# Constant products streamed on TensorE beside the placing of edges and the sums of strips

## The edit

In each turn of the placing TensorE issues four more products of 512 bfloat16 columns between the first and the second MLP layer, of constant operands (the identity and `blk_w`, which holds the block number of each partition), into bank 0. With each strip of a plain sum it issues two more of 256 columns (the identity and `ioc`, read as bfloat16) into bank 0, behind that strip's 24 products. Nothing reads bank 0 in these stages, and the new products neither wait for a semaphore nor raise one.

```diff
-            walk(nc, pe, NQ, [(2, mlp_1), (3, mlp_2), (1, row), (1, update), (0, mlp_t), (1, look)])
+            def stream(k, s):
+                for _ in range(4):
+                    pe.matmul(psv[:, 0, :], identb[:, :], blk_w, start=True, stop=True)
+
+            walk(nc, pe, NQ, [(2, mlp_1), (2, stream), (3, mlp_2), (1, row), (1, update), (0, mlp_t), (1, look)])
...
+            def stream_on(k, s):
+                for _ in range(2):
+                    pe.matmul(psv[:, 0, 0:2 * P], identb[:, :], ioc[:, :].bitcast(BF16), start=True, stop=True)
+
             def summed(hs_no, hl):
-                walk(nc, pe, NS, [add_up(hs_no, hl, ps_sum, parts_conv, 0)])
+                walk(nc, pe, NS, [add_up(hs_no, hl, ps_sum, parts_conv, 0), (0, stream_on)])
```

## What the kernel has to compute

```python
edge_index = jnp.stack([src, dst])
h = relu(_layernorm(x)); x = x + L0(h)   # edge gate (two-layer MLP), then 4 attention layers
h = relu(_layernorm(x)); x = x + L1(h)   # two graph convolutions
h = relu(_layernorm(x)); x = x + L2(h)   # edge gate, weighted messages
h = relu(_layernorm(x)); x = x + L3(h)   # one normalised graph convolution

# the edge gate (of L0 and, with other weights, L2)
gate = silu(edge_attr @ F1W + F1b) @ F2W + F2b

# a graph convolution
agg = segment_sum(x[src], dst, num_segments=n)
out = agg @ w_rel + x @ w_root + b

# attention, per layer
score = (Q[src] * K[dst]).sum(-1) + 0.1 * (edge_attr * Q[src][:, :40]).sum(-1) + logm[dst]
alpha = exp(score - segment_max(score, src)[src]); alpha = alpha / segment_sum(alpha, src)[src]
aggi  = segment_sum(alpha[:, None] * (h[dst] @ Wm), src)
```

## Baseline

| | |
|---|---|
| median of 3 | 13944.97 us (13928.13 to 13950.4) |
| the profiled execution's own time | 13955.24 us |
| its span | 13953.5 us |
| mean granted clock of TensorE | 0.611 |
| PE (TensorE) busy | 11192.2 us, 80% |
| DVE (VectorE) busy | 12072.9 us, 87% |
| ACT (ScalarE) busy | 8513.7 us, 61% |
| POOL (GpSimd) busy | 7321.2 us, 52% |

### Its profile

One profiled execution on the slowest core, in us unless ns is written; L12 is line 12 of the kernel. 1 busy time (PEld: TensorE's weight loads), 2 busy tenths in 40 slices (PEclk: granted clock), 3 DMA queues, 4 the chain that ended last, 5 costly groups with the idle time before them and its releaser, 6 DMA issues.

```text
span 13953.5 us, 633523 instructions
## 1 busy us (share of the span) xinstructions
PE 11192.2 (80%) x194575; PEld 9516.5 (68%) x194575; DVE 12072.9 (87%) x29602; ACT 8513.7 (61%) x28744; POOL 7321.2 (52%) x9217
## 2 busy tenths in 40 slices
PE   3799999577667899799998899899996677686576
PEld 3566666357666777687777777687775666676566
DVE  8688888588998899889998899888988889799997
ACT  0466666385776788678886788768884212167630
POOL 3577777363554555365553555365551455465445
PEclk5555555559558655595557755595556678685596
DMA  9433333866995777487774777487776966589857
GB/s 375 137 84 84 84 84 84 54 193 254 285 285 220 236 190 191 121 314 191 191 191 184 250 191 190 122 316 191 193 192 203 286 187 224 158 300 282 228 204 200
DMA packets 3519408, 2773.01 MB, mean 199 GB/s; under 512 B 2341178, under 2 KB 3123129, under 8 KB 3519019
## 3 DMA queue, kind: packets, MB, share of 16 engines
q1 hardware_dynamic: 2793946, 1087.59, 31.2%
q0 software_dynamic: 236192, 860.68, 21.2%
q10 hardware_dynamic: 489008, 821.78, 16.0%
HBM read 1656.63 MB, written 1112.41 MB: 198 GB/s over the span
## 4 chain that ended last, share of the span: by engine, by line
PE 26%; DVE 25%; issue 14%; DMA 14%; ACT 10%; SPq 6%; DVEq 5%; ACTq 1%; POOL 0%; POOLq 0%
DMA chunk_layer_rows<-arena 6%; DVE arena L1895 6%; PE ps L1203 5%; PE ps L1194 4%; ACT arena L1034 4%; DVE arena L1822 3%; DMA arena<-edge_hot_b 3%; PE ps L1327 3%; PE ps L1294 3%; PE ps L1362 2%; PE ps L1186 2%; DVEq L110 2%; DVE arena L1800 2%; DMA chunk_gated<-arena 2%; DVE small L1853 1%
## 5 line engine op out<-in xcount | busy, mean ns | idle before, releaser
L1327 PE MATMUL ps<-arena 128*128 128x49 bf16 x56160 | 2587.2, 213 | 890.2 <-DVE arena L1838 436.6
L1327 PEld LDWEIGHTS ps<-arena 128*128 128x128 fp8e4 x56160 | 2328.4, 115 | 1202.6 <-issue 1191.3
L1294 PE MATMUL ps<-block_tables,arena 128*128 128x98 bf16 (+2 forms) x56160 | 2433.7, 201 | 588.8 <-DVE arena L1808 277.3
L1294 PEld LDWEIGHTS ps<-block_tables,arena 128*128 128x128 bf16 (+1 forms) x56160 | 2215.3, 99 | 807.7 <-issue 421.6
L777 POOL COPY block_tables<-arena 128x294 bf16 (+2 forms) x2340 | 1427.0, 610 | 2224.5 <-PE ps L1294 1323.7
L970 ACT ACTIVATE arena<-ps 128x392 f32<-128x392 f32 (+1 forms) x3900 | 1711.6, 480 | 1031.8 <-PE ps L1294 648.2
L761 POOL DMA_INDIRECT arena<-chunk_layer_rows,map_a x1040 | 1051.1, 1011 | 2001.6 <-ACT arena L1034 1911.8
L1034 ACT ACTIVATE arena<-arena,small 128x49 f32<-128x49 f32 x8320 | 1996.9, 323 | 104.5 <-ACT small L1026 6.0
L738 POOL DMA_INDIRECT edge_records<-arena x1563 | 1685.4, 1078 | 567.5 <-issue 330.5
L1808 DVE TENSOR_SCALAR arena<-arena,iota_row 128x1024 bf16<-128x1024 uint8 x2080 | 1566.6, 753 | 120.5 <-PE ps L1294 79.8
L1895 DVE CUSTOM_DVE_ANT_0 arena<-ps,arena 128x1024 bf16<-128x1024 f32 x1040 | 1273.1, 1224 | 321.8 <-PE ps L1362 219.2
(11 more groups left out here) (332 smaller groups left out, 20025.5 us busy)
## 6 DMA issues: line engine op xcount, KB each, us to landing
chunk_layer_rows<-arena ACTq DMA_DIRECT2D x1040, 392.0 KB, 3.3
arena<-node_hot_a SPq DMA_DIRECT2D x1820, 128.0 KB
arena<-edge_hot_a SPq DMA_DIRECT2D x1560, 128.0 KB
chunk_gated<-arena ACTq DMA_DIRECT2D x520, 324.0 KB, 2.8
arena<-edge_records SPq DMA_DIRECT2D x1040, 160.0 KB
chunk_rows<-arena ACTq DMA_DIRECT2D x780, 196.0 KB, 1.9
arena<-edge_records SPq DMA_DIRECT2D x520, 196.0 KB
arena<-edge_hot_b SPq DMA_DIRECT2D x780, 128.0 KB
```

Of the source, the lines that this page charges most:

```text
L1294: last = pe.matmul(psv[:, 2 * r + j // tpb, (j % tpb) * w:(j % tpb + 1) * w], hot[:, s, j * P:(j + 1) * P], bt4[:, s, i, 0:w], start=i == ...
L1327: last = pe.matmul(to[s % 2], he4j[:, s % 4, j, :], low_part(i, s, j), start=j == 0 and i == 0, stop=j == C8 - 1 and i == 2)
```

## Measured

Change in run time: +1.5%.

The kernel takes 14146.09 us (median of 8 runs, 14135.39 to 14171.31) against 13942.94 us for the kernel before on the same chip: 1.0151 times, interval 1.014 to 1.0162. It is slower by about 203 us. The profiled execution has a span of 14194.9 us and a mean granted clock of 0.651, against 0.611 before: the clock did rise, and the time rose with it. The mean clock of an execution does not give its time: of nine executions of the kernel before that were timed beside the experiments, two had 0.705 and took 13943.97 and 13921.94 us, where the other seven had 0.611 to 0.614 and took 13915.74 to 13948.92 us. No trace of the two was kept, so the stage in which their clock was up stays open.

What follows compares the result with a forecast made beforehand. GpSimd and TensorE were taken to bind the placing together at 5.5 us a turn, and transfers to pace the sums. Gains of 40 to 80 us and 0 to 30 us gave about 13875 us, range 13800 to 14300 us.

Steps and rivals of the forecast that it cites:

- TensorE and GpSimd bind together: Placing: both engines fill a turn of 5.5 us, so only the smaller excess of the two can be won.
- TensorE's side: Placing: TensorE is busy for 347 of 349 us at a granted clock of 0.50, so it bounds the turn.
- GpSimd's side: Placing: four scatters of 1.08 us, each followed 0.30 us later by the next, cost GpSimd 5.5 us a turn.
- Whether the clock rises: Placing: the added products lift TensorE from the lower clock; faster by over 0.2% was given a chance of 0.52.
- the 4.2 us forecast: Placing, clock up: TensorE's work shrinks to some 3.3 us plus 0.9 us for the added products, under GpSimd's 5.5 us.
- the 7.2 us forecast: Placing, clock low: TensorE's turn becomes 5.5 + 1.7 = 7.2 us.
- The 1.7 us that four products were to cost: Placing: four added products of 512 columns cost about 1.7 us a turn at the lower clock, half at the upper.
- The gain of 40 to 80 us: Placing: less VectorE waiting for TensorE and part of the longer scatter, 0.1 to 0.2 us in each of 391 turns.
- The way to the other side: Placing: uneven products leave the clock low, 391 x 1.7 = 665 us more, 14600 us; slower by over 0.2%: chance 0.35.
- The about 14000 us for half of the time: Placing: whole-kernel time forecast if the clock is up half of the time.
- The plain sums: Strips' sums: transfers set the pace, with DMA engines 82% busy; 0 to 30 us gained over 3 x 260 strips.

## Afterwards

### Why the prediction was wrong

**What bounds the placing.** The prediction said that TensorE and GpSimd bind together in a turn (the work on 4 x 128 edges) of 5.5 us, so that any lengthening of TensorE's turn is paid and most of a shortening is not. TensorE's side held. At the lower clock, turns went from 5.54 us to 7.03 us (the median of those that were low throughout), and VectorE, which waited 0.27 us in each for the rank products, waited 455 / 388 = 1.17 us on average:

```profile
L1653 DVE SCALAR_TENSOR_TENSOR arena<-ps,before 128x512 bf16<-128x512 f32 x388 | 268.3, 691 | 106.0 <-PE ps L1161 106.0
```

```profile
L1661 DVE SCALAR_TENSOR_TENSOR arena<-ps,before 128x512 bf16<-128x512 f32 x388 | 267.4, 689 | 455.2 <-PE ps L1161 455.2
```

The first line is that of the kernel before, the second that of the same instruction after. GpSimd's side held too. Before the change its scatters follow one another 0.305 us apart with 2 us of other waits in the whole stage: 4 x (1.078 + 0.305) = 5.53 us, the turn. After the change and, below it, with eight products in place of four, its rows are:

```profile
L738 POOL DMA_INDIRECT edge_records<-arena x1563 | 1812.7, 1160 | 752.5 <-issue 367.3
```

```profile
L738 POOL DMA_INDIRECT edge_records<-arena x1563 | 1754.2, 1122 | 566.9 <-issue 422.7
```

With four products GpSimd is held up for 185 us and its scatters are 127 us longer in all, which is the 310 us of the stage. Taken by groups of four scatters, worked out from the trace: in 200 of them GpSimd waits, and they take 6.87 us on average, close to TensorE's 7.03 us; in the other 189 it does not, and they take 5.77 us, its own pace, where a turn took 5.54 us before. With eight products it is never held up, in a turn of 5.71 us. So where the clock is up GpSimd bounds the stage, as the prediction said.

**Whether the clock rises: the step that failed.** The prediction took an upper clock through the placing for the likeliest case, with 4.2 us of work for TensorE in a turn. The clock was up for a quarter of the stage: 0.63 granted over it, where 0.50 is the lower level and 1.00 the upper. The two ends were sized well: 3.95 us median (4.38 us mean) with the clock up, for the 4.2 us forecast, and 7.03 us with the clock low, for the 7.2 us forecast. The share was not. Sorted by TensorE's turns, 95 turns wholly at the upper clock were shorter than before by 95 x 1.16 = 110 us, TensorE catching up with the other engines, and 257 turns with the clock low throughout or for most of it were longer by 175 x 1.54 + 82 x 1.71 = 410 us. The other 38 add 14 us, and the sum is 314 us for the 310 us of the stage.

The 1.7 us that four products were to cost at the lower clock was read off the first layer, whose three products of the same width take 1.68 us; by that, four would be 2.24 us. From one start to the next the four took 1.68 us at the lower clock and 0.87 us at the upper, so the term was of the right size, though that row does not give it.

**What a risen clock would give: a second step that failed.** The gain of 40 to 80 us was to come from shorter waits and from a part of the longer scatters. With eight products the clock was 0.94 and no gain came: the kernel took 14004.2 us, 70 us over before. The scatters did not get shorter but longer, 1.122 us on average for 1.078, and over 1563 of them that is 69 us. Four products at an upper clock throughout were not reached by any run.

**The main cause of the measured outcome.** Four products of 512 columns in each turn of the placing are executed mostly at 1.2 GHz, on an engine that bounds the stage at that clock. Alone they make the kernel 1.0194 times as long (14216.0 for 13934.1 us). That the cost hangs on the clock is shown from both sides: with eight products in place of four the clock was 0.94 in the placing, TensorE no longer held GpSimd up, and the kernel took 14004.2 us, 70 us over before; with the four spread one by one over the turn the clock stayed at 0.50 and it took 14464.8 us, 531 us over before. The plain sums gave a part of it back: with their products alone the kernel took 13891.1 us, 43 us less.

The Trainium skill, page "TensorE: Matmul & The Clock Gate", Part 1, says that the gate follows how busy the array has been lately and that half rate is the default. This case's traces agree in the two levels and in the rise after the dense burst. But busy in the sense of the profile's rows is not enough: before the change TensorE was busy for 347 of 349 us of a slice and stayed at 0.50.

**The way to the other side.** The measured 14146 us lie inside the range of 13800 to 14300 us, but on the slower side of the kernel before, where 13875 us were forecast. The prediction gave it as products that come too unevenly, with 14600 us for a clock that stays low and about 14000 us for one that is up half of the time. The sizes were near: 14465 us was measured with the clock low throughout, in a kernel without the sums' products. The about 14000 us for half of the time do not follow from the prediction's own terms: half of 391 turns at 7.2 us and half at GpSimd's 5.5 us are 332 us more, about 14275 us. The mechanism was named the wrong way round. Products spread evenly over the turn never lifted the clock, the burst lifted it for a quarter of the stage, and the burst of double length for most of it (0.94).

**The plain sums.** The prediction expected transfers to set their pace, and 0 to 30 us. The clock rose from 0.72 to 0.97 and 43 us came, by its interval 24 to 59 us, so at the upper end of that range or above it. Transfers do matter: 260 strips in 343 us are 1.32 us each, where strips without such a wait follow one another in 1.25 us (GpSimd's 0.95 us for a gather and 0.30 us before the next), and after the change TensorE still waits for the hot edges. Its timeline after the change, and below it two strips behind such a wait before the change:

```profile
11407.11 0.38 PE L1385 MATMUL ps<-iota_col,ident_bf 128*128 128x256 bf16 x2
...
11408.65 0.77 PE L1331 MATMUL ps<-arena 128*128 128x49 bf16 x24 [1.16 <-DMA arena<-edge_hot_b]
```

```profile
13808.05 2.16 PE L1327 MATMUL ps<-arena 128*128 128x49 bf16 x48 [1.27 <-DMA arena<-edge_hot_b]
```

What changed is what follows such a wait. Before, two strips in a row took TensorE 2.16 us at the lower clock, 1.08 us each; now one takes 0.77 us, and the strips that a late load held back are caught up sooner. That this is how the 43 us come about is read from the trace and was not isolated by a run; that they come with the sums' products alone is measured.

### What to carry to other kernels

Work added to lift TensorE's clock is a wager with two prices: its columns at the lower clock, paid for certain where TensorE bounds the stage, and what the upper clock returns, paid only in the turns that reach it. The second is capped by the engine that bounds the stage next: here GpSimd, at 5.7 us a turn for 5.5 us before, so that even with the clock at 0.94 nothing was won. Read the granted clock of the stage afterwards; a value in between (0.62 here) means that both are being paid; no filler at all, and enough of it to hold the clock, were both better here (13934 and 14004 us against 14216). Try such filler first where the engine has slack at the lower clock as well, as in the plain sums, and in one burst, not spread (which the placing shows; in the sums it was not tried).

### What the runs showed of the hardware that was not expected

- The same 2048 columns a turn lifted the clock when they stood in one burst behind the 1536 of the first layer (0.64) and never when they were spread (0.50, 1500 us without a rise).
- A turn without any wait of TensorE, its matmuls back to back for 7.0 us, is no guard against the lower clock: such turns stood at 1.2 GHz through most of the stage after the change.
- The clock was 0.50 with four products for most turns and 0.94 on average with eight: the step from one regime to the other was steep.
- What long scatters have in common can be read from the traces. Worked out from the starts and ends of all 1563: each one over 1.2 us (287 before, 297 after, 260 with eight products) overlaps three instructions of VectorE, the comparison for the look-up (L1640 after) and the two subtractions behind it (L1645, L1647); those that touch none of the three take 0.97 us on average and never over 1.01 us. That VectorE's instructions are what makes them long was not isolated by a run. One after the change, with the three in it:

```profile
2206.71 2.07 POOL L738 DMA_INDIRECT edge_records<-arena  x1 [0.30 <-ACT arena L874]
...
2207.29 0.41 DVE L1640 TENSOR_TENSOR arena<-arena 98x512 bf16<-98x512 bf16 x1
...
2207.62 0.31 DVE L1645 TENSOR_TENSOR arena<-arena 128x160 f32<-128x160 f32 x1
...
2207.97 0.32 DVE L1647 TENSOR_TENSOR arena<-arena 128x160 f32<-128x160 f32 x1
```
